# The value products of an attention step in smaller pieces, with one slot of the maxima between two of them

### What is the reference?

```python
def attend(qx, kx, vx):
    scores = jnp.einsum('bhqd,bhkd->bhqk', qx, kx) * scale
    return jnp.einsum('bhqk,bhkd->bhqd', jax.nn.softmax(scores, axis=-1), vx)
first_ctx = attend(qb[:, :, 0], k, v)[:, :, None]
...
inner = jnp.einsum('bhlqd,bhlkd->bhlqk', mq, exp_k) * scale
first_band = jnp.einsum('bhlqd,bhkd->bhlqk', mq, kb[:, :, 0]) * scale
last_band = jnp.einsum('bhlqd,bhkd->bhlqk', mq, kb[:, :, -1]) * scale
band = jnp.concatenate([first_band, inner, last_band], axis=-1)
aw = jax.nn.softmax(band, axis=-1)
mid_ctx = jnp.einsum('bhlqk,bhlkd->bhlqd', aw[..., wn:4 * wn], exp_v)
...
x = x + _L0_attn_ref(_layernorm(x, axis=-1), ...)
```

### What does the change do?

In the first two steps of a group of heads the 512 queries are multiplied in four pieces of 128 in place of two of 256, with a `yield` after each of the first three. In the other seven steps a `yield` is added between the two pieces of 128 queries. TensorE's program puts one slot of the maxima at each `yield`, as long as the step has any left. The number of slots of a step and their order among themselves stay the same.

```diff
                 if step < 2:
-                    for half in range(2):
-                        last = add(0, slice(256 * half, 256 * half + 256), slice(512 * step + 256 * half, 512 * step + 256 * half + 256), start=half == 0)
-                        if half == 0:
+                    for k in range(4):
+                        last = add(0, slice(P * k, P * k + P), slice(512 * step + P * k, 512 * step + P * k + P), start=k == 0)
+                        if k < 3:
                             yield
                 else:
                     t = key_tile
                     last = add(0, slice(0, P), slice(0, P), stop=t == TILES - 1)
+                    yield
                     last = add(0, slice(P, 2 * P), slice(P * t, P * t + P), stop=t == TILES - 1)
                     yield
```

### What did one profiled run look like?

One profiled execution on the slowest core, in us unless ns is written; L12 is line 12 of the kernel. 1 busy time (PEld: TensorE's weight loads), 2 busy tenths in 40 slices (PEclk: granted clock), 3 DMA queues, 4 the chain that ended last, 5 costly groups with the idle time before them and its releaser, 6 DMA issues.

```text
span 1142.2 us, 30924 instructions
## 1 busy us (share of the span) xinstructions
PE 902.2 (79%) x11038; PEld 602.6 (53%) x11039; DVE 664.0 (58%) x1464; ACT 464.3 (41%) x787; POOL 319.4 (28%) x310
## 2 busy tenths in 40 slices
PE   3996887989898988999985778727985878777771
PEld 2653433545454544454454667626974766666661
DVE  5663575867776776767504666566652454545451
ACT  1331103555554545454672444413432444444441
POOL 4100000010110011010102444445771454545454
PEclk9998976999999999999996566557996999899995
DMA  5559300131312131212007932215327444444440
GB/s 174 168 160 248 113 1 3 30 71 31 71 33 70 32 70 35 68 33 69 4 3 221 288 107 92 83 39 183 132 104 252 69 80 80 78 77 82 72 56 10
DMA packets 106118, 102.66 MB, mean 90 GB/s; under 512 B 12404, under 2 KB 95553, under 8 KB 105873
## 3 DMA queue, kind: packets, MB, share of 16 engines
q1 hardware_dynamic: 90384, 83.65, 25.9%
q0 software_dynamic: 15616, 17.36, 8.9%
HBM read 46.93 MB, written 47.06 MB: 82 GB/s over the span
## 4 chain that ended last, share of the span: by engine, by line
PE 51%; DMA 14%; DVE 13%; issue 11%; ACT 3%; POOL 2%; SPq 2%; DVEq 2%; ACTq 1%; POOLq 0%
PE banks L1219 9%; DMA y<-xn,blk_rows 6%; PE banks L1172 6%; DMA y<-xn,w_raw 5%; DVE mx L712 5%; PE banks L1429 5%; PE banks L1142 3%; PE banks L1168 3%; PE banks L1194 3%; PE banks L1173 3%; PE banks L1369 2%; PE banks L1382 2%; PE banks L1442 2%; PE banks L1344 2%; PE banks L1192 2%
## 5 line engine op out<-in xcount | busy, mean ns | idle before, releaser
L712 DVE TENSOR_REDUCE mx<-banks 128x1 f32<-128x320 f32 (+2 forms) x576 | 290.6, 526 | 95.1 <-PE banks L1173 46.1
L1012 ACT ACTIVATE probs<-banks 128x640 f32<-128x640 f32 (+1 forms) x288 | 213.1, 774 | 216.2 <-PE banks L1200 157.1
L1429 PE MATMUL banks<-xT,w_hi 128*128 128x256 f16 x896 | 162.0, 279 | 2.1 <-issue 0.8
L1219 PE MATMUL banks<-probs,v 128*32 128x128 f32 (+2 forms) x3840 | 153.6, 275 | 2.4 <-issue 1.4
L1442 PE MATMUL banks<-w_hi,xT 128*128 (+1 forms) x448 | 89.6, 288 | 57.6 <-ACT xT L1103 38.3
L1429 PE MATMUL banks<-xT,w_lo 128*128 128x256 f16 x448 | 125.0, 279 | 0.0
L377 POOL DMA_DIRECT2D q_stack<-mT x32 | 17.4, 548 | 350.9 <-DVE mT L728 350.8
L1172 PE MATMUL banks<-k_stack,q_stack 128*64 128x128 f16 x768 | 96.3, 248 | 12.5 <-DVE mx L712 6.4
L1219 PEld LDWEIGHTS banks<-probs,v 128*32 128x32 f32 x3840 | 82.8, 110 | 40.1 <-issue 13.6
L1429 PEld LDWEIGHTS banks<-xT,w_hi 128*128 (+1 forms) x896 | 90.0, 100 | 15.4 <-issue 2.7
L1173 PE MATMUL banks<-k_stack,q_stack 128*64 128x192 f16 (+1 forms) x768 | 97.9, 254 | 0.0
(11 more groups left out here) (172 smaller groups left out, 1491.1 us busy)
## 6 DMA issues: line engine op xcount, KB each, us to landing
slots<-blank SPq DMA_DIRECT2D x10, 1060.0 KB, 15.6
w_raw<-in_w_all SPq DMA_DIRECT2D x9, 768.0 KB, 5.7
k_stack<-qk_parts SPq DMA_DIRECT2D x96, 64.0 KB, 2.2
q_stack<-qk_parts SPq DMA_DIRECT2D x96, 64.0 KB, 2.2
blk_rows<-slots SPq DMA_DIRECT2D x20, 265.0 KB, 2.8
w_raw<-slots SPq DMA_DIRECT2D x20, 265.0 KB, 2.8
v_rows<-v_out SPq DMA_DIRECT2D x16, 272.0 KB, 4.0
v<-v_rows SPq DMA_DIRECT2D x8, 544.0 KB, 4.4
```

The source lines that it names most:

```text
L712: nc.vector.tensor_reduce(mx[:, pair, col:col + 1], WORK[r][:, 0:width], AX.X, ALU.max).then_inc(work_used[r], 1)
L1012: nc.scalar.activation(probs[q % 3][:, 2 * p:2 * p + 2, 0:width], ST[p][:, :, 0:width], ACT.Exp, scale=SCALE).then_inc(exped[p], 1)
L1219: last = nc.tensor.matmul(PO[32 * k:32 * k + 32, bank, at:at + tokens.stop - tokens.start], V[hf][:, which, key_tile, h * VW:h * VW + 32], ...
L1429: last = nc.tensor.matmul(ps[:, base + r, GROUP * m:GROUP * m + GROUP], w[:, e, which, c, P * m:P * m + P], (x_lo if lo else x_hi)[r][:, c ...
```

### What were the times without the change?

| | |
|---|---|
| median of 3 runs | 1143.13 us (1136.72 to 1144.34) |
| time of the profiled execution | 1143.95 us |
| its span | 1142.2 us |
| TensorE (PE) busy | 902.2 us, 79% |
| VectorE (DVE) busy | 664.0 us, 58% |
| ScalarE (ACT) busy | 464.3 us, 41% |
| 200 to 250 us, in the self attention | PE 45.58, DVE 36.03, ACT 26.83 of 50 us; granted clock 1.00 |
| value products (L1219), matmuls | 3840, 153.6 us busy |
| reductions of the maxima (L712) | 576, 290.6 us busy, 526 ns each |

### What was expected?

TensorE was taken to set the pace, VectorE close behind; 20 us of waits given back, 19 us paid for cuts and a few us more where reductions are 512 wide gave 1140 us, range 1123 to 1155 us.

### Did it help?

The kernel now needs 0.99% more time.

| | median us | runs |
|---|---|---|
| before | 1144.26 (1131.99 to 1148.09) | 12 |
| after | 1154.40 (1147.72 to 1157.40) | 12 |

The ratio is 1.0099, with a 95% interval of 1.0071 to 1.0127: the change makes the kernel about 10 us, 1.0%, slower.

A forecast was written before the change was run, and what follows sets the result against it.

The forecast's parts named there:

- the steady step: Step with five slots, 2.91 us between value products: TensorE sets the pace, VectorE needs 2.56 us for its five reductions.
- the waits given back: TensorE's 131 waits for reductions, 37.0 us in all: about 21 us really lost, some 20 us expected back from even spacing.
- the fixed cost of more cuts: On TensorE, about 0.15 us per added cut between kinds of product; 18 cuts a unit, 7 units with slots: 19 us.
- Steps without slots issue the same work and change nothing: Steps of the kernel that hold no slots: claimed to issue the same work, so no change in time.
- a sum in which only waits and cuts have a price: On TensorE's path: 20 us given back, 19 us paid, a few us more where reductions are 512 wide: 1140 us.
- The way to slower that was named, 1156 us: Evenly spaced slots return only the shorter waits while every cut costs 0.15 us; slower by over 1% had chance 0.18.

### Why was the prediction wrong?

The kernel before took 1144.26 us and the kernel after 1154.40 us, a ratio of 1.0099 (1.0071 to 1.0127); 1140 us was forecast, slightly faster, with a chance of 0.54 for no difference over 1%.

**The main cause of the measured outcome is time lost at the two jumps back of the loop over the units: TensorE idled longer there, by where its code now lies, and then worked longer at half clock, to which the new order added.** Cutting the value products of the first two steps into four adds 64 matmuls and 64 weight loads to each unit, so the loop begins 128 instructions later. At its two jumps back TensorE idled 6.3 and 6.0 us in place of 3.2 and 2.6 us, and ran on at half clock for longer (granted clock 0.50 from 350 to 360 us, where before had 1.00; 17.1 and 20.4 us in all in place of 3.4 and 3.5 us). The two intervals with a jump grew by 7.6 and 8.1 us: 6.5 us of it are more idle time, and the remaining 9.2 us are put down to the lower clock. An interval without a jump took 53.6 us in place of 53.8 us.

That the place of the code sets the idle time is shown by two runs. With the finer pieces in the units outside the loop alone, the loop's own code untouched but 128 instructions later, the idle times were 6.2 and 6.3 us and the kernel took 1153.59 us, a ratio of 1.0073. With the loop 256 instructions later they were 3.0 us each, and the time was that of before (ratio 1.0009).

That the order has a share in the loss is shown by a third. With the finer pieces in every unit but the slots in their old order, the idle times were 6.4 and 6.5 us, as in the change, but the kernel took only 1147.25 us, a ratio of 1.0037 (1.0008 to 1.0067), and the stretches at half clock were 6.9 and 13.6 us. So the longer code accounts for some 4 us of the 10 us, and the other 6 us or so came when the order was changed as well.

**Right: the steady step.** The prediction said that the waits given back and the fixed cost of more cuts cancel. A step with five slots took 2.91 us before and after. A cut cost 0.15 us as forecast: a value product of 256 queries cut in two took 0.72 us in place of 0.57 us. The waits of the most frequent kind of slot for a reduction fell from 37.0 to 16.0 us. How much of that reached the time (20 us were forecast) was not measured apart, only that gain and cost cancel. With only the added yield between the two pieces of 128 queries in the later steps the kernel took 1143.91 us, a ratio of 1.0002; there the units without a jump gained 0.6 us each (53.2 us), which the longer time at half clock took back.

**The step that failed: "Steps without slots issue the same work and change nothing", and with it a sum in which only waits and cuts have a price.** The first two steps of a group issue more instructions in every unit, the last one too, which has no slots. The sum had no term for the jumps, where 6.5 us of idle time were added, and none for the clock, to which 9.2 us are put down. The profile of before had the warning: two waits of the first score of a unit for "issue", 5.8 us in all and 3.2 us at the longest, each at a jump of the loop.

**The way to slower that was named, 1156 us, came near the time but not by its cause.** It had every cut cost 0.15 us with only the shorter waits returned; a steady unit of 53.6 us against 53.8 us shows that no such loss took place. That the time came near 1156 us is luck.

**How instructions come.** The instruction queue q8 carried packets of 16 KB: 84 packets and 1.38 MB before. In the 4 us between the jump and the first score, before fetched one such block; after fetched two in its 7 us. The packets of a whole execution tell the same: after carried 90, which is four for its 1024 further instructions and one for each of the two jumps. The run with the loop 128 instructions later carried 87, one for its 256 further instructions and two for the jumps; the run with the loop 256 instructions later carried 86, two for its 512 and none for the jumps. The Trainium skill, in "Runtime: NRT & Kernel Launch", section "Instruction fetch mechanics", says that instructions come in blocks of 256, one ahead of use in straight code, and that "A taken branch whose target isn't in the current 2-page window forces a DMA fetch of the target page before execution can continue". By that rule a loop's head near the end of its block needs a second block soon after. The runs agree with it: 128 instructions later doubled the idle time, 256 restored it.

**The clock.** In the traces the granted clock fell to its lower level, 1.2 GHz, after TensorE had idled, and the stretch at that level varied more than the idle time: idle times of 2.6 to 3.2 us were followed by 3.4 us of it in before and by up to 17.1 us with the late yield alone. In three pairs of kernels with equally many instructions, the one with the new order had the lower mean clock over all its executions: 0.875 and 0.881 (the late yield alone, and before), 0.874 and 0.883 (the change, and its pieces in the old order), 0.863 and 0.877 (the new order and the old, with the finer pieces inside the loop alone). Why the order does this, no run shows. The Trainium skill, in "TensorE: Matmul & The Clock Gate", Part 1, describes two levels of 1.2 and 2.4 GHz, set by how busy TensorE has recently been, with effects that vary from run to run. The traces agree as far as they go: their clock records hold only the shares 0.50 and 1.00, and the mean over the program lay between 0.867 and 0.879 in the twelve executions of the change.

**What stays open.** The whole change with the loop's head put back where it was took 1164.49 us (ratio 1.0177, four runs), with idle times at the jumps of 4.5 and 3.9 us, 2.0 us at units without a jump, and a mean clock of 0.91 in the self attention. With the finer pieces inside the loop alone, the jumps idled 3.4 and 2.9 us, as before, but the kernel took 1151.96 us (ratio 1.0062). So where other points of the loop fall matters as well, as at the unit in the middle of its body (1.9 us of idle time in place of 0.9 us). The run with the pieces outside the loop alone, too, lost more (1.0073) than the one with them everywhere in the old order (1.0037), at like idle times at the jumps; in the middle of the body it waited 2.0 us, the other 0.9 us. There TensorE waits for the last transfer of the maxima, which landed 0.2 us ahead of the first score. In all eight traces that transfer took 2.8 to 3.5 us in the 17 cases where a fetch of instructions began 0.5 to 1.1 us behind its issue, and 1.8 to 2.4 us in 46 of the other 47; that the fetch holds the transfer up is argued from this, not shown. What sets the length of a stretch at the lower clock, and so the larger part of the loss, was not settled. No run has the added yields of the first two steps without those of the later steps, so the share of each in the order's cost is not known.

### What carries over to other kernels?

A change that adds instructions to an unrolled loop moves all code behind it: read the idle time at each jump back ("issue" at the first instruction of the body) before and after, beside the steady step, before its order is praised or blamed. To tell the two apart, run the longer code in the old order: here it showed that some 4 of 10 us came with the code and the rest with the order. On an engine near its limit, trading waits against more switches between kinds of product can come to nothing, as 2.91 us a step before and after show. An idle time of some microseconds on TensorE is to be priced with the slower clock behind it, to which here more was lost (9.2 us) than to the idle time itself (6.5 us).

### What did the runs show of the hardware?

- Moving a loop's head by 128 instructions on TensorE, with no change of the loop, took the idle time at its jumps from 3.2 and 2.6 us to 6.2 and 6.3 us, with one more packet of 16 KB fetched at each; moving it by 256 gave 3.0 and 3.0 us and no more packets there.
- With idle times of 3.2 and 2.9 us at the jumps, as before, the mean granted clock from 190 to 600 us was 0.96 in one kernel and 0.99 in the other: like idle times did not bring like clocks.
- A transfer of 8 KB from SBUF to SBUF took 2.8 to 3.5 us in place of 1.8 to 2.4 us where a fetch of TensorE's instructions began 0.5 to 1.1 us behind its issue (17 cases in eight traces).
- The same loop of cross attention ran in 134 us in one execution (of after) and 145 us in another (of before), at mean granted clocks of 0.68 and 0.61, from the same code.
